# A selective-scan layer on one core: operand stack built on the chip, jobs in pieces from a table

### Which function is being tuned?

```python
# x (32, 64, 1024); R = 16 states, 4 experts of rank 16, adapters picked per batch row
u  = x @ W + (x @ loraA[ids1]) @ loraB[ids1]
xp = u @ xproj_w.T                      # dt_in (32), B (16), C (16)
dt = softplus(dt_in @ dt_proj_w.T + dt_proj_b)
h_t = exp(dt_t * A) * h_(t-1) + dt_t * B_t * u_t      # per channel and state, over 64 steps
y_t = sum_n h_t[n] * C_t[n] + D * u_t
x1 = x + y
r  = x1 @ W2.T + bias2 + (x1 @ lora2A[ids2].T) @ lora2B[ids2].T
gates = softmax(top2(r @ router_w.T))
out = x1 + sum_e gates_e * (r @ expA_e.T) @ expB_e.T * 4
```

### What was edited?

The split is now made ahead of the transposes: ACT copies the high part of dt*u twice, GpSimd subtracts for the low part between them, and PE transposes eight slices of 3 x 32 = 96 columns into PSUM, from where ACT copies them to the stack of 96 partitions (high, low, high). `put_stack` and its DRAM scratch are gone. `dtz`, `x1T` and `cond` fill a PSUM bank in pairs (512 columns). Long jobs are cut into pieces by a range `ks` of the contraction, the table names the PSUM bank of each job, and a sort puts the short jobs of a unit ahead of its long piece. The adapter's product `xr` takes both parts of GA in one stationary operand. The groups are unrolled, with tables of their own for the first and the last two.

```diff
 JOBS = {
-    (0, 0): [("x1T", -2), ("dtxT", 1), ("dtz", 2)],
-    (0, 1): [("xT", 0), ("xT", 1)],
...
+    (0, 0): [stack(2), job("cond", 1, "A", (4, 6)), stack(3)],
+    (0, 1): [job("cond", 1, "A", (6, 8)), job("x1T", 0, "B")],
+    (0, 2): [job("cond", 2, "A", (0, 4)), job("x1T", 1, "B")],
...
+    (7, 3): [job("cond", 1, "A", (0, 4), 2)],
 }
+JOBS = {at: sorted(JOBS[at], key=lambda q: q[0] in ("cond", "xproj", "xr")) for at in JOBS}

         def groups(eng, body):
-            body(0)
-            with eng.Fori(1, GROUPS - 1) as G:
-                body(G)
-            body(GROUPS - 1)
+            for g in range(GROUPS):
+                body(g, g % 2)

 # SyncE
-            def put_stack(g, i):
-                t, par = K * g + i, i % 2
-                for hl, made in enumerate([hi_made, taken["dtxT"]]):
-                    wait_alone(sp_e, sp_passed, made, t + 1, stack_in[par], 32 * (K // 2 * g + i // 2))
-                    sp_e.dma_start(parts_scratch[par, hl].rearrange("p a t -> a p t"),
-                                   parts[:, hl, :].bitcast(fp32)).then_inc(parts_out, 16)
-                wait_alone(sp_e, sp_passed, parts_out, 32 * (t + 1), dBx_full, UNITS * (t - 1))
-                for hl in range(2):
-                    sp_e.dma_start(
-                        stack[64 * hl:64 * (hl + 1), par, :, :, :]...,
-                        parts_scratch[par, hl]....to_broadcast([2, QT, P // QT * T])).then_inc(stack_in[par], 16)

 # GpSimd
+            def make_low(G, i):
+                pool.wait_ge(hi_made, K * G + i + 1)
+                pool.tensor_tensor(HL[:, :, 1, :].bitcast(fp32), dtx[:, :].rearrange("p (q t) -> p q t", q=NQ),
+                                   HL[:, :, 0, :].bitcast(fp32), ALU.subtract).then_inc(lo_made, 1)

 # ScalarE
+            def make_high(G, i):
+                t = K * G + i
+                act.wait_ge(dtx_made, t + 1)
+                wait(act, full["stack"], 2 * t)
+                act.activation(HL[:, :, 0:3:2, :], dtx...to_broadcast([P, NQ, 2, Q]), ACT.Copy).then_inc(hi_made, 1)
...
+                if name == "stack":
+                    half = i % 2
+                    wait(act, dBx_full, UNITS * (K * g + i // 2 - 2) + 3 + half)
+                    act.activation(stacked[0:ROWS, i // 2 % 2, NQ // 2 * half:NQ // 2 * (half + 1), :]...,
+                                   psum[0:ROWS, :], ACT.Copy).then_inc(taken[name], 1)

 # TensorE
-                elif name == "dtxT":
-                    pe.wait_ge(dtx_made, K * g + i + 1)
-                    for tt in range(TT):
-                        last = tr(psum[:, P * tt:P * (tt + 1)], dtx[:, P * tt:P * (tt + 1)], P)
+                elif name == "stack":
+                    pe.wait_ge(lo_made, K * g + i // 2 + 1)
+                    for a in range(NQ // 2):
+                        part = HL[:, NQ // 2 * (i % 2) + a, :, :].bitcast(fp32).rearrange("p h t -> p (h t)")
+                        last = tr(psum[0:ROWS, P * a:P * (a + 1)], part, P)
...
                 s, half, p = UNITS * t + un, un // 2, un % 2
-                if un == 0:
-                    pe.wait_ge(stack_in[j % 2], 32 * (K // 2 * G + j // 2 + 1))
+                if half == 0:
+                    wait_alone(pe, pe_passed, taken["stack"], 2 * t + p + 1)
-                for b in range(2):
-                    for a in range(2):
-                        q = 4 * p + 2 * b + a
-                        o = dBx[un % 2][:, 512 * b:512 * (b + 1)]...[:, :, QT * a:QT * (a + 1)]
-                        last = mm(o, stack[:, j % 2, q % 4, q // 4, :],
-                                  Bd[:, q, HS * half:HS * (half + 1), :].rearrange("p n t -> p (n t)"), True, True, ...)
+                for a in range(NQ // 2):
+                    q = NQ // 2 * p + a
+                    o = dBx[un % 2][:, :].rearrange("p (b n q t) -> p b q n t", b=2, n=HS, q=2)[:, a // 2, a % 2, :, :]
+                    last = mm(o, stacked[0:ROWS, j % 2, q, :], Bd[0:ROWS, q, HS * half:HS * (half + 1), :], True, True)
```

More of the change, by code:

```diff
@@ L69 @@
[L69 to L81, removed]
@@ L82, with job, stack @@
-OF_PREVIOUS = {"mid", "h2T", "mid2", "gate", "gm", "out"}
-OF_NEXT = {"xT", "GAs", "xr", "cond", "xproj", "Bst"}
+OF_PREVIOUS = {"x1T", "FB", "A2T", "mid", "h2T", "mid2", "gate", "gm", "out"}
+OF_NEXT = {"cond", "xproj", "Bst"}
+OF_AFTER_NEXT = {"xT", "GAs", "xr"}
+def job(name, i, bank, ks=None, ahead=None):
+    if ahead is None:
+        ahead = -1 if name in OF_PREVIOUS else 1 if name in OF_NEXT else 2 if name in OF_AFTER_NEXT else 0
+    return name, i, bank, ks, ahead
+def stack(i):
+    return job("stack", i, "Y")
@@ new lines @@
+JOBS = {at: sorted(JOBS[at], key=lambda q: q[0] in ("cond", "xproj", "xr")) for at in JOBS}
+FIRST = {at: [q for q in JOBS[at] if q[4] >= 0 and (q[0] != "cond" or q[4] == 2)] for at in JOBS}
+for _i in range(4):
+    FIRST[0, _i].append(job("xT", _i, "AB"[_i % 2], ahead=1))
+FIRST[0, 2].append(job("GAs", 0, None, ahead=1))
+FIRST[1, 0].append(job("xr", 0, "B", (0, 4), ahead=1))
+FIRST[1, 1].append(job("xr", 0, "B", (4, 8), ahead=1))
+for _n in range(2 * K):
+    _q = FIRST[(6 + _n) // 4, (6 + _n) % 4]
+    _q.append(job("cond", _n // 2, "A", ((0, 4), (4, 8))[_n % 2]))
@@ new lines @@
+SIXTH = {at: [q for q in JOBS[at] if q[4] < 2] for at in JOBS}
+FINAL = {at: [q for q in JOBS[at] if q[4] < 1 and not (q[0] == "dtz" and q[1] >= K // 2) and not (q[0] == "stack" and q[1] >= 2 * K)]
+         for at in JOBS}
+for _at, _q in (((4, 1), job("x1T", 0, "A", ahead=0)), ((4, 3), job("A2T", 0, "A", ahead=0)), ((5, 1), job("FB", 0, "A", ahead=0)),
+                ((5, 2), job("x1T", 1, "A", ahead=0)), ((7, 0), job("x1T", 2, "B", ahead=0)), ((7, 0), job("mid", 0, "A", (0, 2), 0)),
+                ((7, 1), job("mid", 0, "A", (2, 4), 0)), ((7, 2), job("mid", 0, "A", (4, 6), 0))):
+    FINAL[_at].append(_q)
@@ L164, in layer_kernel @@
         b_raw = h[0:1, 0, :]
-        b_part = [stack[0:1, i, :, :, :].rearrange("p a tt d -> p (a tt d)") for i in range(2)]
+        b_part = [Bd[0:1, 2 * i:2 * i + 2, :, :].rearrange("o q n t -> o (q n t)") for i in range(2)]
         G_n = h[0:EM + E, 1, :]
@@ L229, in nth, with jobs_of, ended_at, ended_before @@
             return per_group.get(name, 1) * G + i + 1
[L231 to L242, removed]
+        def jobs_of(G, par, j, un):
+            table = {0: FIRST, GROUPS - 2: SIXTH, GROUPS - 1: FINAL}.get(G, JOBS)
+            for name, i, bank, ks, ahead in table[j, un]:
+                yield name, i, G + ahead, (par + ahead) % 2, yp[j % 2] if bank == "Y" else None if bank is None else jb["AB".index(bank)], bank, ks
+        def ended_at(G, par, j, un):
+            for name, i, g, gpar, psum, bank, ks in jobs_of(G, par, j, un):
+                if ks is None or ks[1] == K:
+                    yield name, i, g, gpar, psum
+        def ended_before(G, par, j, un):
+            if un:
+                return ended_at(G, par, j, un - 1)
+            if j:
+                return ended_at(G, par, j - 1, UNITS - 1)
+            if G == 0:
+                return ()
+            return ended_at(G - 1, 1 - par, K - 1, UNITS - 1)
         def groups(eng, body):
-            body(0)
-            with eng.Fori(1, GROUPS - 1) as G:
-                body(G)
-            body(GROUPS - 1)
+            for g in range(GROUPS):
+                body(g, g % 2)
         x_tok = x.rearrange("b s d -> (b s) d").rearrange("(g tt p) d -> g p tt d", tt=TT, p=P)
@@ L385, in _, with body @@
                 load_W(1, o)
-            def body(G):
-                last = isinstance(G, int) and G == GROUPS - 1
-                first = isinstance(G, int) and G == 0
+            load_lora_a(1)
+            load_lora_b(1)
+            def body(G, par):
+                last = G == GROUPS - 1
+                first = G == 0
+                two_more = G + 2 < GROUPS
                 for j in range(K):
@@ L397, in body @@
                                 load_xres(G - 1, K - 1, t - 1)
[L398 to L405, removed]
+                        if (j, un) == (0, 1) and not first:
+                            spread_c(G, UNITS - 1)
+                        if (j, un) == (2, 0) and two_more:
+                            load_lora_a(G + 2)
                         if (j, un) == (3, 2):
                             load_lora2(G)
-                        for name, i, g in jobs_of(G, j, un):
-                            if name == "dtxT":
-                                put_stack(g, i)
+                        if (j, un) == (6, 0) and two_more:
+                            load_lora_b(G + 2)
+                        for name, i, g, gpar, psum in ended_at(G, par, j, un):
                             if name == "Bst":
@@ L451, in _ @@
             step(pool.memset(own_batch[:, :], 1.0))
-            v = own_batch[:, :].rearrange("p (b t) -> p b t", b=GB_)
-            select(v, [[-R, GB_], [0, STEPS]], 0, 1, ALU.is_ge, 0.0)
```

(109 more changed lines are left out.)

535 lines of the change are left out of this document (260 added, 275 removed).

### What does the profiler show before the change?

One profiled execution on the slowest core, in us unless ns is written; L12 is line 12 of the kernel. 1 busy time (PEld: TensorE's weight loads), 2 busy tenths in 40 slices (PEclk: granted clock), 3 DMA queues, 4 the chain that ended last, 5 costly groups with the idle time before them and its releaser, 6 DMA issues.

```text
span 1885.7 us, 21191 instructions
## 1 busy us (share of the span) xinstructions
PE 1069.4 (57%) x6360; PEld 922.2 (49%) x6360; DVE 824.2 (44%) x757; ACT 651.0 (35%) x1634; POOL 678.6 (36%) x350
## 2 busy tenths in 40 slices
PE   5925555476536645557644764555654674546435
PEld 4624444455436544455544554544653564535434
DVE  2234335354345433654345543535435453365444
ACT  3323334324334324323333332432433442433331
POOL 1023335234343333434334433523434333353343
PEclk9956777678768777677777777767876777776667
DMA  8652342324332242323424234232433234221210
GB/s 196 229 138 70 98 124 69 77 79 141 93 90 58 99 132 86 89 73 103 112 77 110 71 116 125 70 79 76 141 92 92 56 105 127 85 76 47 59 45 34
DMA packets 151484, 180.87 MB, mean 96 GB/s; under 512 B 81353, under 2 KB 122313, under 8 KB 142926
## 3 DMA queue, kind: packets, MB, share of 16 engines
q1 hardware_dynamic: 143758, 172.10, 31.9%
q10 hardware_dynamic: 7616, 7.34, 1.7%
HBM read 145.72 MB, written 33.69 MB: 95 GB/s over the span
## 4 chain that ended last, share of the span: by engine, by line
DMA 42%; SPq 16%; PE 15%; issue 15%; POOL 5%; DVE 5%; ACT 3%; POOLq 0%; DVEq 0%; ACTq 0%
DMA stack<-parts_scratch 18%; DMA parts_scratch<-parts 14%; SPq L269 9%; PE jb L887 8%; DMA xres<-in_x 5%; POOL hC L485 4%; DMA out<-obuf 4%; PE yp L1020 3%; PE dBx L887 3%; SPq L268 2%; DVE h L861 2%; SPq L306 2%; SPq L301 1%; PE jb L891 1%; ACT dA L523 1%
## 5 line engine op out<-in xcount | busy, mean ns | idle before, releaser
L485 POOL TENSOR_TENSOR hC<-h,Cb 128x1024 f32<-128x1024 f32 x256 | 630.2, 2463 | 1027.6 <-DVE h L861 884.9
L861 DVE TENSOR_TENSOR_SCAN h<-dA,dBx 128x1024 f32<-128x1024 f32 x256 | 583.5, 2282 | 675.4 <-PE dBx L887 612.4
L887 PE MATMUL dBx<-Bd,stack 128*128 128x256 f32 x1024 | 232.2, 360 | 603.3 <-DMA stack<-parts_scratch 569.7
L887 PEld LDWEIGHTS dBx<-Bd,stack 128*128 128x128 f32 x1024 | 179.6, 244 | 647.7 <-issue 462.6
L523 ACT ACTIVATE dA<-dt,negA 128x252 f32<-128x252 f32 x1024 | 420.2, 493 | 50.4 <-DVE h L861 50.3
L1020 PE MATMUL yp<-ident,hC 128*128 128x128 f32 x2048 | 344.8, 325 | 10.7 <-DVE x L688 8.4
L1020 PEld LDWEIGHTS yp<-ident,hC 128*128 128x128 f32 x2048 | 298.9, 170 | 11.4 <-issue 8.6
L887 PE MATMUL jb<-xT,Wst 128*128 128x256 f32 x1536 | 215.7, 301 | 49.5 <-DVE obuf L807 44.7
L887 PEld LDWEIGHTS jb<-xT,Wst 128*128 128x128 f32 x1536 | 203.9, 206 | 57.8 <-DVE obuf L807 49.6
L550 ACT ACTIVATE x1T<-jb 128x256 f32<-128x256 f32 x64 | 23.9, 384 | 601.7 <-PE jb L891 601.5
L548 ACT ACTIVATE parts<-jb 128x256 fp32r<-128x256 f32 x64 | 24.4, 382 | 225.1 <-PE jb L891 223.1
(11 more groups left out here) (111 smaller groups left out, 819.8 us busy)
## 6 DMA issues: line engine op xcount, KB each, us to landing
Wst<-W_scratch SPq DMA_DIRECT2D x58, 1024.0 KB, 17.0
stack<-parts_scratch SPq DMA_DIRECT2D x128, 256.0 KB
parts_scratch<-parts SPq DMA_DIRECT2D x128, 128.0 KB
Cb<-c_scratch SPq DMA_DIRECT2D x32, 512.0 KB, 18.7
W_scratch<-Wst SPq DMA_DIRECT2D x8, 1024.0 KB, 5.7
xres<-in_x SPq DMA_DIRECT2D x64, 128.0 KB, 11.7
out<-obuf SPq DMA_DIRECT2D x32, 256.0 KB, 2.5
xin<-in_x ACTq DMA_DIRECT2D x28, 256.0 KB, 14.7
```

The lines of the kernel that those rows point to most:

```text
L485: pool.tensor_tensor(hC[:, un % NHC, :].rearrange("p (n b t) -> p b n t", n=HS, b=2), h[:, un % NH, :].rearrange("p (b n t) -> p b n t", n ...
L861: dve.tensor_tensor_scan(h[:, un % NH, :], dA[:, half % NDA, UNIT * p:UNIT * (p + 1)], dBx[un % 2][:, :], 0.0, ALU.mult, ALU.add).then_inc ...
L887: return pe.matmul(o, lhsT, rhs, start=start, stop=stop, **kw)
```

### What were the times without the change?

| | us |
|---|---|
| time, median of 3 | 1876.38 |
| lowest and highest of 3 | 1875.94, 1881.92 |
| span of the profiled execution | 1885.7 |
| PE (TensorE matmul) busy | 1069.4 (57%) |
| PEld (weight load, overlaps PE) busy | 922.2 (49%) |
| DVE (VectorE) busy | 824.2 (44%) |
| POOL (GpSimd) busy | 678.6 (36%) |
| ACT (ScalarE) busy | 651.0 (35%) |
| chain that ended last, DMA | 42% |
| chain that ended last, SyncE's queue (SPq) | 16% |
| chain that ended last, PE | 15% |

### What happened to the run time?

The kernel now needs 41.8% less time.

The changed kernel takes 1095.3 us (median; 1093.59 to 1095.42) against 1878.57 us for the kernel before: 0.5818 of its time, 95% interval 0.5801 to 0.5835.

A forecast was written before the change was run, and what follows sets the result against it. With PE's wait for the stack gone, PE was taken as the longest engine: 1886 less 630 of wait, less 120 of clock, plus 60 for transposes, about 1196. Predicted 1195 us, between 1100 and 1310.

The forecast's parts named there:

- PE waits for the stack to come back: Before each channel block's first product: PE stood 68.9 us of a 205 us stretch until the stack was back from DRAM.
- 630 us of wait: PE's wait for the stack before each block's first product: 2.46 us a unit over 256 units, all saved.
- 120 us of clock: PE's 1069 busy us at clock 0.75 would be some 940 at 0.85; 120 us of that comes off the path.
- the conditioner's pieces: The same 26 matmuls of a piece on PE took 5.61 us at one place, 3.50 at another; more at the second expected.
- 60 us for six more transposes a block: Eight 96-column transposes on PE where two stood: six more a block at 0.16 us each, over 64 blocks, add 60 us.
- copies of 512 columns in place of two of 256 save DVE and ACT a little: Wider copies on DVE and ACT: a little saved, no size given.
- The floor: DVE's 3.1 us a unit limits the kernel to no less than 790 us, without setup and tail.
- the slower case: PE stays at the low clock and waits every block for ACT and GpSimd's split: about 1950 us; slower given 0.02.

### Why was the prediction wrong?

**The main cause of the measured 783 us.** The kernel before was slow because its copies through DRAM were narrow: the read ran over an outermost dimension of 2, and while it ran the DMA share was 0.13 of 16 engines. With the same trips and bytes in a wide order of dimensions (128 rows written, four reads over 32 partitions) the old kernel took 1251.5 us instead of 1886, which is 635 us, and leaving the trips out altogether gave 657 (1226.6 us). The remaining 130 us or so are the rest of the change, less what the transposes for the new stack cost (see below). From the other side, the changed kernel with a trip put back took 1156.7 us when it was wide and 2022.8 us when its outermost dimension was 2. Moving the stack onto the chip got rid of the narrow copies; that it left DRAM was worth little by itself, 25 us in the old order (1251.5 to 1226.6 us).

**The cause that the forecast gave: PE waits for the stack to come back.** The wait was read rightly from the trace (569.7 us of it in the whole execution), but taking that wait alone away saved little: with all trips kept and PE no longer waiting for them the kernel still took 1791.7 us, 92 us less. Residual input, C and W came late instead. How much of that is copies held up in the DMA engines and how much SyncE standing in its own wait for the write (446 us there) wasn't separated; with the copies made wide both shrank, W's landing from 17.0 to 5.5 us and SyncE's wait to 160.5 us. So the trips were the right thing to remove, for another reason than the one given.

**The terms "630 us of wait" and "120 us of clock".** Together 750 us; without the trips 657 us went. PE's busy time fell from 1069.4 to 940.3 us, 129 us, so the term for the clock had the right size, in part by luck: it was worked out for a clock of 0.85 with busy time going as one over the clock, and at the 0.89 that came this rule would give 893 us (1069.4 x 0.743 / 0.89). Nor did it come where the forecast looked for it, in the conditioner's pieces, the products with W, of which it had read one at a low and one at a better price: these fell only from 215.7 to 206.1 us, the sums behind the wait from 344.8 to 293.9 and the products dBx from 232.2 to 198.6. The idle time fell from 816 to 280 us, 537 us: the 630 were drawn from a stretch of 205 us in which a unit took 7.3 us, where the whole trace has 569.7 us of that wait, and part of it came back as waits for DVE and ACT in the old order.

**The term "60 us for six more transposes a block".** With the transposes and the copies behind them left out, the changed kernel took 996.7 us: all eight cost 99 us. The two old ones a block had 27.2 busy us in the run without trips, so six more are worth some 70 us, an estimate. One takes 0.15 us in a run of four, as the forecast had it, but PE also waits 88 us before them for the split and for the bank.

**The step that failed: the rest of the change stands in the sum at nothing.** The forecast said of the pairs of jobs in one PSUM bank that "copies of 512 columns in place of two of 256 save DVE and ACT a little", and had no term for them, for the jobs cut into pieces or for the unrolled groups. Measured, that rest is worth about 200 us. With no trips on either side it is 230 us: the old order took 1226.6 us, the changed kernel without the stack's transposes 996.7 us, and the old order's two transposes a block are in that difference. With wide trips on either side, and without the sort, it is 191 us (1251.5 to 1060.4 us). ACT's busy time did not fall but rose, from 651.0 to 703.4 us, and DVE's fell from 824.2 to 767.7 us.

Measured terms give 1884 - 657 + 99 - 230 = 1096 us; the forecast's were 1886 - 750 + 60 - 0. (That the measured ones meet the 1095.3 us proves nothing, as each is a difference of two of these runs.) Two errors, of 93 and 39 us, made the forecast too short and the missing 230 us made it too long; that it was only 100 us off is luck.

Of the 230 us the loop has 26 (1226.6 to 1200.3 us, unrolled) and the cutting into pieces 19 (1015.9 to 996.7 us). PE's busy time is 940.3 us in the one and 851.1 us in the other, and 44 of these 89 us are work that is no longer done: the two transposes a block (27.2 us), and the adapter's product `xr` with both parts in one operand (38.8 to 22.1 us). These are not to be added to the loop and the pieces, which act through the same idle time and clock. How the pairs and the earlier loads of the adapters share in the rest was not tried.

**PE's clock.** It rose from 0.743 to 0.934 as a mean, where 0.85 was taken; the two levels are 1.2 and 2.4 GHz. Putting 48 transposes of no use into PE's wait raised it from 0.743 to 0.842 and shortened the sums from 325 to 313 ns, so the idle time in that wait was part of what kept it low; the time did not fall (1912.4 us), as PE still waited for the copies. The Trainium skill, "TensorE: Matmul & The Clock Gate", section "What's actually happening", has activity release a throttle that is the default; the trace agrees. What the step from 0.85 to 0.934 is worth cannot be had by dividing: for the same 6360 matrix instructions busy time times clock is 795 us in the kernel before (1069.4 x 0.743) and 837 without the trips (940.3 x 0.89).

**The floor and the slower case.** DVE's 3.1 us a unit held as a floor: a unit takes 3.8 us in the middle of the changed kernel. The slower case had PE at its low clock and waiting in every block for the split, 1950 us; PE did not keep to the low clock, and its wait for GpSimd's part of the split came to 56.2 us in all, so it did not come.

**What bounds it now.** The chain that ended last gives GpSimd 51% and PE 3%, busy time gives PE 84%. Leaving out 61 busy us of GpSimd gained 36 us, leaving out PE's transposes (88 busy us) and ACT's copies 99: each holds up the others, and neither share tells what an engine's relief is worth. One part of the change, the sort that puts the short jobs ahead of the long piece, costs: without the sort 1084.7 us (0.5748 of before, against 0.5818 with it). With the subtraction on DVE besides, it took 1073.3 us; and with the stack made through DRAM by wide copies in the changed table, 1060.4 us, the fastest here that does all of the work.

### What carries over to other kernels?

Before a trip through DRAM is designed away, look at the DMA share while it runs alone: 0.13 of 16 engines says that two do the work, and then the order of the dimensions is the first thing to change. A wait in the trace names where the delay was felt; take the wait alone away, with the traffic kept, before it is put down as the gain. When a change has many parts, price "the same, without the disputed part" on both sides, so that the rest is not set to zero.

### What did the runs show that was not expected?

A narrow copy holds up other copies far beyond its own bytes: in the kernel before, W's 1 MB landed after 17.0 us, with the same trips made wide after 5.5 us. A gain can be smaller on the chip than through memory: eight transposes a block cost 99 us, a wide trip in the same table 61 us beside them, and the trip alone, without the sort, ended at 1060.4 us against 1084.7 us for the on-chip stack without the sort. Some of these 24 us come from the split, whose subtraction the version with the trip makes on DVE: the on-chip stack with the subtraction on DVE took 1073.3 us.
